# Cross-attention and gated feed-forward on eight cores: a pair is scored for exp two steps behind its maximum in place of three

**Profiler page.** One profiled execution on the slowest core, in us unless ns is written; L12 is line 12 of the kernel. 1 busy time (PEld: TensorE's weight loads), 2 busy tenths in 40 slices (PEclk: granted clock), 3 DMA queues, 4 the chain that ended last, 5 costly groups with the idle time before them and its releaser, 6 DMA issues.

```text
span 76.8 us, 1568 instructions; the slowest of 8 cores (76.4 to 76.8 us)
## 1 busy us (share of the span) xinstructions
PE 67.3 (88%) x587; PEld 45.5 (59%) x587; DVE 50.9 (66%) x114; ACT 40.3 (52%) x80; POOL 28.8 (37%) x39
## 2 busy tenths in 40 slices
PE   1999999979968999999998999979999699999700
PEld 1998878846723434335444553539888378988200
DVE  4425458652889888988999969454566962685710
ACT  0800352350447987888778857694634182456200
POOL 5933006302200009999999943000033654000000
PEclk9999999999999999999999999999999999999999
DMA  0699983334379600599200000000000000040022
GB/s 0 201 237 272 245 124 100 101 98 135 127 34 156 218 10 0 35 163 196 29 0 0 13 0 0 0 0 0 9 0 0 0 0 0 0 137 9 0 74 72
DMA packets 5672, 5.36 MB, mean 70 GB/s; under 512 B 544, under 2 KB 4768, under 8 KB 5664
## 3 DMA queue, kind: packets, MB, share of 16 engines
q1 hardware_dynamic: 4000, 3.48, 16.5%
q0 software_dynamic: 1328, 1.18, 12.5%
q10 hardware_dynamic: 336, 0.59, 2.9%
HBM read 4.33 MB, written 0.52 MB: 63 GB/s over the span
## 4 chain that ended last, share of the span: by engine, by line
PE 65%; DVE 17%; ACT 6%; issue 4%; POOL 2%; DVEq 0%; POOLq 0%; ACTq 0%
PE banks L899 11%; PE banks L921 8%; PE banks L758 7%; PE banks L830 7%; PE banks L913 6%; DVE neg_max L422 5%; PE banks L716 5%; PE banks L727 5%; PE banks L739 5%; PE banks L869 3%; PE banks L772 3%; DVE largest L438 2%; DVE xn L382 2%; DVE stats L357 2%; PE banks L775 1%
## 5 line engine op out<-in xcount | busy, mean ns | idle before, releaser
L422 DVE TENSOR_REDUCE neg_max<-banks 128x2 f16<-128x512 f32 x32 | 20.5, 690 | 4.3 <-PE banks L758 4.1
L610 ACT ACTIVATE probs<-banks 128x1024 f32<-128x1024 f32 x16 | 16.3, 1019 | 0.5 <-PE banks L792 0.5
L758 PE MATMUL banks<-k_stack,q_stack 64*128 64x256 f16 x64 | 10.6, 273 | 1.6 <-DVE neg_max L422 1.0
L792 PE MATMUL banks<-q_aug,k_stack 64*128 64x256 f16 x64 | 10.6, 274 | 0.0
L604 ACT ACTIVATE q_aug<-banks 128x256 f16<-128x256 f32 x16 | 6.1, 384 | 8.2 <-PE banks L775 8.1
L899 PE MATMUL banks<-xt_h,w 128*128 128x256 f16 x48 | 9.2, 273 | 0.5 <-DVE xt_l L464 0.5
L830 PE MATMUL banks<-probs,v_pad 128*32 128x256 f32 x128 | 9.2, 387 | 0.0
L899 PE MATMUL banks<-xt_l,w 128*128 128x256 f16 x48 | 9.2, 273 | 0.0
L758 PEld LDWEIGHTS banks<-k_stack,q_stack 64*128 64x128 f16 x64 | 3.4, 94 | 9.0 <-DVE neg_max L422 7.2
L635 ACT ACTIVATE probs<-banks 128x256 f32<-128x256 f32 x12 | 4.6, 381 | 6.1 <-PE banks L899 5.5
L496 DVE SCALAR_TENSOR_TENSOR probs<-banks,probs 128x256 f32<-128x256 f32 x12 | 5.0, 419 | 4.1 <-ACT probs L635 4.0
(11 more groups left out here) (80 smaller groups left out, 109.6 us busy)
## 6 DMA issues: line engine op xcount, KB each, us to landing
x<-in_x SPq DMA_DIRECT2D x2, 256.0 KB, 5.9
out<-x SPq DMA_DIRECT2D x4, 128.0 KB, 2.3
ctx_f<-in_ctx_t ACTq DMA_DIRECT2D x2, 192.0 KB, 6.2
w<-in_wg POOLq DMA_DIRECT2D x1, 384.0 KB, 7.3
w<-in_wu POOLq DMA_DIRECT2D x1, 384.0 KB, 6.6
w<-in_wd POOLq DMA_DIRECT2D x1, 384.0 KB, 8.4
wq_f<-in_wq SPq DMA_DIRECT2D x1, 256.0 KB, 6.1
wo_f<-in_wo SPq DMA_DIRECT2D x1, 256.0 KB, 8.1
```

The costliest lines, as they stand in the source:

```text
L422: nc.vector.tensor_reduce(neg_max[s % NEG_MAXES][:, :, HALF * e], bank(MAX_BANK[e]).rearrange("q (h k) -> q h k", h=NT), AXX, ALU.max, neg ...
L610: nc.scalar.activation(probs[b][:, p].rearrange("k e j q -> k e (j q)"), banks[:, first:first + 2, :], ACT.Exp).then_inc(pair_exp, 1)
L758: last = nc.tensor.matmul(bank(MAX_BANK[e])[:, N * h:N * (h + 1)], q_stack[b][half(e), column(b, p), P * h:P * (h + 1)], k_stack[b][half(e ...
L792: last = nc.tensor.matmul(bank(SCORE_BANK[s % 2] + e)[:, N * k:N * (k + 1)], k_stack[b][half(e), column(b, p), P * k:P * (k + 1)], q_aug[s ...
```

**Starting point.**

| what | value |
|---|---|
| time, median of 3 runs | 79.3 us (79.14 to 79.46) |
| the profiled execution's own time | 78.83 us |
| its span, slowest core | 76.8 us (cores: 76.4 to 76.8) |
| TensorE (PE) busy | 67.3 us, 88% of the span |
| VectorE (DVE) busy | 50.9 us, 66% |
| ScalarE (ACT) busy | 40.3 us, 52% |
| GpSimd (POOL) busy | 28.8 us, 37% |
| chain that ended last | PE 65%, DVE 17%, ACT 6%, issue 4%, POOL 2% |

**Computes.**

```python
# x: (16, 256, 256), ctx: (16, 256, 192); 16 heads of 16 columns; feed-forward width 768
h = layernorm(x)
q, k, v = split_heads(h @ Wq), split_heads(ctx @ Wk), split_heads(ctx @ Wv)
x = x + merge(softmax(q @ k.T * 16 ** -0.5) @ v) @ Wo + bo
h = layernorm(x)
x = x + (silu(h @ (wg / 127).T) * (h @ (wu / 127).T)) @ (wd / 127).T
```

**Modification.** The lag between a pair's maximum and its scoring for exp is 2 steps and no longer 3.

```diff
 DOWN_LAG = 3
-LAG = 3
+LAG = 2
```

**Forecast.** The prediction took the middle steps as bound by TensorE. At the end, the 0.73 us to win and the later last maximum cancel; with 0.15 us for the loop the time is about 79.4 us, range 78.6 to 80.2.

**After the run.** The edit cost 1.6% of the run time.

With the change the kernel takes 80.61 us (80.37 to 80.67) against 79.3 us (79.14 to 79.46): ratio 1.0155, 95% interval 1.013 to 1.0179. It is slower by about 1.3 us. The profiled execution took 80.67 us, with a span of 78.6 us.

A forecast was written before the change was run, and what follows sets the result against it.

The forecast's parts named there:

- The copy just fits into a middle step: Middle steps: copy of the maximum would allow the next load at 31.16, which comes at 31.17; 0.02 us on some seven steps.
- The 0.15 us term: Loop through the copy of the maximum: 0.02 us lost on each of some seven steps, 0.15 us in all.
- The first values and the way out run 1.2 us earlier: Start: exp of the first pair precedes the 0.59 us values copy; first value matmuls at about 24.8, not 26.01.
- One half of the projection, about 0.55 us, stands ahead of the last maximum: End: output projection half precedes the last maximum's scores; last maximum 0.6 us later at 43.5, residual again near 45.25.
- Only the 0.73 us in which VectorE stands for the projection is there to win: End: VectorE stood 0.73 us for the output projection, until 45.27, after the largest weight; nothing else to win there.
- The strongest way to slower: Copy gates nearly every step, 0.07 us lost on each of twelve, 80.2 us; slower by over 0.5% had chance 0.30.

**Why the prediction was wrong.**

The change was forecast to move nothing, 79.4 us with 78.6 to 80.2; it made the kernel 1.3 us slower, 80.61 us, outside the range.

The main cause is the short loop. With a lag of 2 TensorE can't begin a step before the maximum that it transposed at the end of the step just before has been copied by ScalarE, and that wait stands ahead of the step's own maximum scores too. With the pairs alone moved to lag 2, the values and the first batch's way out (normalisation, transposes, output projection) in their old places, the kernel took 80.06 us, 1.0106 times the kernel before (1.0087 to 1.0125). With the same pairs scored from a copy that was made a step earlier, so that only the wait was gone, it took 79.15 us, 0.9985 times (0.9964 to 1.0007). In the traces the first matmul of the feed-forward comes 0.92 us later with the wait than without it. Adding the wait alone to the kernel before delayed that matmul by 0.76 us.

It is not the only cause. The whole change delays that matmul by 1.29 us: the pairs' move by 0.87 us, the values one step up by 0.17 us more, and the first batch's way out one step up by 0.25 us more. These are differences in this order and not separate prices. Without the wait, the values one step up alone cost 0.75 us: they then wait 0.32 us for the exp of the second pair, and by the sixth step 0.43 us is lost. With the wait they cost 0.17 us, since both stalls fall in the same first steps. So taking the wait out of the whole change wins only 0.33 us in the traces (80.3 us), and 0.96 of the 1.29 us stays.

Point by point, with positions counted from the second step's transposes:

- *The copy just fits into a middle step, 0.02 us lost on each of seven.* This is the step that failed first. The middle steps were read rightly: between the sixth and the twelfth step the kernel with the wait alone loses another 0.11 us (0.75 less 0.64). But the sum left out the steps before the first values, where nothing fills the gap between transposes and copy: by the sixth step's transposes the loop was 0.64 us behind with the wait alone and 0.77 us with the whole change. The 0.15 us term measured 0.76 us with the wait alone. The release from the copy to TensorE's next load, 0.06 us in the sum, was 0.08 us in a step with values (27.89 to 27.97 us of the span) and 0.22 us in the fifth step (24.67 to 24.89); why it is longer there stays open.
- *The first values and the way out run 1.2 us earlier.* The first values did come 0.92 us earlier, but that lead was not kept. It was 0.74 us at the transposes ahead of the way out's first step (17.20 against 17.94) and 0.33 us at those ahead of its second (19.24 against 19.57). Between them lies a gap on VectorE whose cause is open (last section).
- *One half of the projection, about 0.55 us, stands ahead of the last maximum, which comes 0.6 us later.* The place was right, the size was not: that half takes 1.13 us, and 0.23 us of waiting for its input comes on top. VectorE stood 1.14 us ahead of the last maximum's reduction, and the last maximum was out 2.12 us later (26.10 against 23.98), with the loop's delay in it.
- *Only the 0.73 us in which VectorE stands for the projection is there to win.* Right: after the change that wait is gone. It was paid for nearly three times over by the late last maximum, so gain and loss did not cancel: the residual comes 1.31 us later (27.76 against 26.45).
- *The strongest way to slower: the copy gates nearly every step, 0.07 us on each of twelve, 80.2 us.* Twelve times 0.07 us on top of 79.3 us is 80.1 us. The gate was the right one and the shape was not: it takes most of its toll in two steps of the start. The prediction took the middle steps as the rule for all; after the change TensorE is filled in a step with values, but stands 0.79 us ahead of the fifth step. The Trainium skill's page "Perfetto Trace Analysis", section "Optimization Strategy", says that a kernel may have several regimes with a different most contended engine in each. The trace agrees as far as these two steps go.

The 0.55 us for one half of the projection is about the time of one fp32 matmul, and the half holds two, which the profile lists as four records. The Trainium skill's page "FP8 and Floating Point Precision", section "TensorE Precision Notes", states that true FP32 takes four passes through the array. The trace agrees roughly: the two fp32 matmuls of 256 columns take 1.13 us, 0.57 us each, where eight fp16 matmuls of that shape in the feed-forward before the change take 1.05 us, 0.13 us each.

**What to carry to other kernels.**

Before a software pipeline is shortened by a step, find the steps in which nothing fills the gap: the filling and draining steps, not the typical one. Where a chain through another engine ends within some hundredths of a microsecond of the next step's start, as the copy did here, it is already a gate wherever the filler is missing. And when work moves ahead of a late event, price what it pushes back on that event with the full duration of its rows, since an engine that works in order delays everything behind it.

**What the runs showed of the hardware that was not expected.**

In all four kernels with the values one step up, VectorE stands 0.35 us between the last copy of the first batch's values (L429) and the next reduction, though TensorE's matmul for that reduction (the second of the step, started at 36.29) lay ahead of it. Timeline of VectorE after the change:

```profile
36.30 0.42 DVE L429 COPY o_t<-banks 128x256 f32<-128x256 f32 x1 [0.23 <-PE banks L830]
37.08 1.29 DVE L422 TENSOR_REDUCE neg_max<-banks 128x2 f16<-128x512 f32 x2 [0.35 <-PE banks L758]
```

And with the values at their old step (the pairs alone at lag 2, scored from the earlier copy):

```profile
36.39 0.42 DVE L429 COPY o_t<-banks 128x256 f32<-128x256 f32 x1 [0.27 <-PE banks L830]
36.75 1.29 DVE L422 TENSOR_REDUCE neg_max<-banks 128x2 f16<-128x512 f32 x2
```

From the copy to the reduction it is 0.78 us in the one and 0.36 us in the other, and the gap is the same on the three cores that were read in each of these kernels. GpSimd's long operations lie differently against it on different cores, so they do not explain it. What does was not tried and stays open. It is part of what the values one step up cost.
